# A prologue in another order and a tail in halves: one fused cross-attention and quantised FFN kernel on one core

**Profiler page.** The page is one execution under the profiler, slowest core; times in us unless marked ns, Lnnn a source line. Parts: engine busy times, 40 slices in busy tenths (PEclk is TensorE's granted clock), DMA queues, the critical chain, the costliest instruction groups (busy, mean ns, idle before and its releaser), DMA issues.

```text
span 194.9 us, 2766 instructions
## 1 busy us (share of the span) xinstructions
PE 183.9 (94%) x883; PEld 142.8 (73%) x883; DVE 152.1 (78%) x323; ACT 123.3 (63%) x257; POOL 128.3 (66%) x112
## 2 busy tenths in 40 slices
PE   8918999999999999999999999999999999998883
PEld 3704557888888889888888888888888888876431
DVE  2495657889996898499899967998999618996574
ACT  3513489767787778477876857687767476763331
POOL 6582438979989586569667595979585868740120
PEclk9975699999999999999999999999999999999999
DMA  5737701104211510151043004300000000000001
GB/s 149 231 123 211 202 35 48 55 2 118 100 22 43 170 25 0 21 176 43 0 120 113 10 2 115 113 12 0 0 20 0 3 2 0 0 0 5 0 0 47
DMA packets 10262, 11.39 MB, mean 58 GB/s; under 512 B 6080, under 2 KB 8448, under 8 KB 10248
## 3 DMA queue, kind: packets, MB, share of 16 engines
q1 hardware_dynamic: 9816, 10.90, 19.7%
q10 hardware_dynamic: 432, 0.31, 0.5%
HBM read 10.97 MB, written 0.23 MB: 57 GB/s over the span
## 4 chain that ended last, share of the span: by engine, by line
PE 81%; DVE 13%; ACT 2%; issue 1%; POOL 1%; POOLq 0%; DVEq 0%; ACTq 0%
PE p_m L901 10%; PE p_sw L917 10%; PE p_sw L922 9%; PE p_sw L918 9%; PE p_n L947 7%; PE p_n L952 7%; PE p_n L949 7%; PE p_n L940 5%; PE p_n L958 3%; DVE w L715 3%; PE p_sw L1002 2%; PE p_n L848 2%; DVE nt L1116 1%; PE p_n L966 1%; ACT silu L499 1%
## 5 line engine op out<-in xcount | busy, mean ns | idle before, releaser
L328 POOL TENSOR_TENSOR e_lo<-e_full,e_hi 125x448 fp32r<-125x448 f32 x80 | 105.7, 1332 | 34.9 <-ACT e_full L464 33.9
L598 DVE TENSOR_REDUCE chunk_max<-p_m 112x1 f32<-112x500 f32 x84 | 56.0, 672 | 16.6 <-PE p_m L901 15.8
L462 ACT ACTIVATE e_hi<-p_sw 125x448 fp32r<-125x448 f32 x80 | 43.6, 545 | 32.0 <-PE p_sw L922 31.6
L464 ACT ACTIVATE e_full<-p_sw 125x448 f32<-125x448 f32 x80 | 43.2, 540 | 0.0
L917 PE MATMUL p_sw<-q_hi,ctxT_lo 96*125 96x448 f32 x96 | 41.1, 428 | 0.0
L922 PE MATMUL p_sw<-q_hi,ctxT_hi 97*125 97x448 f32 x96 | 35.4, 369 | 0.0
L918 PE MATMUL p_sw<-q_lo,ctxT_hi 96*125 96x448 f32 x96 | 35.1, 366 | 0.0
L901 PE MATMUL p_m<-ctxT_hi,q_hi 96*112 96x500 f32 x84 | 32.4, 392 | 0.1
L947 PE MATMUL p_n<-e_hi,ctx_hi 125*128 125x448 f32 x80 | 29.5, 368 | 0.0
L952 PE MATMUL p_n<-e_lo,ctx_hi 125*128 125x448 f32 x80 | 29.3, 366 | 0.0
L949 PE MATMUL p_n<-e_hi,ctx_lo 125*96 125x448 f32 x80 | 29.1, 364 | 0.0
(11 more groups left out here) (210 smaller groups left out, 225.8 us busy)
## 6 DMA issues: line engine op xcount, KB each, us to landing
ctxT_in<-ctxT_d SPq DMA_DIRECT2D x7, 562.5 KB, 4.5
ctx_in<-ctx_d SPq DMA_DIRECT2D x8, 468.8 KB
ctx_nat<-ctx_d SPq DMA_DIRECT2D x8, 93.8 KB
ctxT_in<-ctxT_d SPq DMA_DIRECT2D x3, 187.5 KB, 2.8
q_hi<-maxima SPq DMA_DIRECT2D x28, 0.4 KB, 1.9
wqT<-wqT_d SPq DMA_DIRECT2D x2, 128.0 KB, 2.6
wout<-wout_d SPq DMA_DIRECT2D x1, 256.0 KB, 9.0
wkT<-wkT_d ACTq DMA_DIRECT2D x2, 96.0 KB, 2.3
```

The source lines that it names most:

```text
L328: pool.tensor_tensor(e_lo[:, k, :], e_full[:, k, :], e_hi[:, k, :], ALU.subtract)\
L462: act.activation(e_hi[:, k, :], p_s[n % 2][0:KT, 0:HQ], ACT.Exp, scale=SCALE)\
L464: act.activation(e_full[:, k, :], p_s[n % 2][0:KT, 0:HQ], ACT.Exp, scale=SCALE)\
L598: dve.reduce_max(chunk_max[:, c // NM, c % NM:c % NM + 1], p_mb[c % NM][0:GQ, 0:MC], AX.X)\
```

**Timings so far.**

| What | us |
|---|---|
| median of 3 runs (lowest, highest) | 197.0 (195.57, 197.77) |
| the profiled execution | 196.75 |
| its span | 194.9 |
| PE, DVE, POOL, ACT busy | 183.9, 152.1, 128.3, 123.3 |
| mean granted TensorE clock, as a share of full speed | 0.974 |
| first score matmul of the main loop starts at | 25.91 |
| last transpose of weights done, last normalisation starts at | about 174.7 |

**Reference program.**

```
q = (x @ Wq) ; k = context @ Wk ; v = context @ Wv          # x is layernormed first
attn = softmax(q k^T * SCALE) ; out = (attn v) @ Wout + bout
x = x + out
xq = fake_quant(layernorm(x))        # scale = sigmoid(clip) * max|x| / 127, over all tokens
h  = fake_quant(silu(xq @ Wg^T) * (xq @ Wu^T))              # again one maximum over all
x  = x + h @ Wd^T                                           # all three weights rounded too
```

**Change tried.**

- **DVE** casts piece 1 of `ctxT_hi` too. The Newton step and `shift_made` stand ahead of all three `first_chunk`. `q_lo` of head 5 moves to tile 1.
- **POOL** waits for `shift_made`, then casts piece 2 only, and makes `ctxT_lo` in three subtractions.
- **PE**: 2 + 2 `busy` matmuls leave (one ahead of the folding, one in it, two ahead of `first_max_chunks(0)`), 3 come in ahead of its last chunk. `first_max_chunks(2)` stands ahead of `query(0)`. The first three rows wait for three maxima and stand ahead of `query(4)`; `query(5)` moves behind the scores of tile 0.
- **ACT**: `split_q(3)` stands ahead of the copy of the rows, the cast of batch 1's first piece (`ctxT1_hi(0)`) behind `split_q(4)`, `split_q(5)` behind the exponentials of tile 0.
- **Tail**: the reciprocals of the last normalisation are taken for both halves at once (3 instead of 6). The residual of the last pair is added by a matmul with the identity, and DVE reads the sum from PSUM. Gate part 0 and its silu go in halves of 224 columns; the order of the parts is 0, 2, 1; half of part 2's product moves from POOL to DVE; the maxima of parts 0 and 2 are written as two more columns of `hh[:, 1, :]`, and one maximum over these 450 columns closes. ACT casts part 1 of `hq`. `busy` in the tail: 3, 10, 6, 11, 7 instead of 4, 10, 6, 12, 8.

```diff
@@ POOL, prologue
-            for k in range(1, NM):
-                pool.wait_ge(first_ctxT_loaded[k], 16)
-                pool.tensor_copy(ctxT_hi[0][0:C, key_piece(k)], ctxT_in[0][:, key_piece(k)]).then_inc(s.ctxT0_rest_made, 1)
-                pool.wait_ge(s.ctxT0_rest_made, k)
+            pool.wait_ge(s.shift_made, 1)
+            pool.wait_ge(first_ctxT_loaded[2], 16)
+            pool.tensor_copy(ctxT_hi[0][0:C, key_piece(2)], ctxT_in[0][:, key_piece(2)]).then_inc(s.ctxT0_rest_made, 1)
             pool.wait_ge(s.ctxT0_hi_made, 1)
-            pool.tensor_tensor(ctxT_lo[0][:, :], ctxT_in[0][:, :], ctxT_hi[0][0:C, :], ALU.subtract)\
-                .then_inc(s.first_ctxT_lo_made, 1)
+            pool.wait_ge(s.ctxT0_rest_made, 2)
+            for k in range(NM):
+                pool.tensor_tensor(ctxT_lo[0][:, key_piece(k)], ctxT_in[0][:, key_piece(k)], ctxT_hi[0][0:C, key_piece(k)],
+                                   ALU.subtract).then_inc(s.first_ctxT_lo_made, 1)
@@ ACT, prologue
-            ctxT1_hi(0)
+            split_q(3)
             row_copy(0, slice(0, 3 * GQ))
-            split_q(3)
             row_copy(1, slice(3 * GQ, HQ))
             split_q(4)
-            split_q(5)
+            ctxT1_hi(0)
@@ DVE, prologue
+            dve.wait_ge(first_ctxT_loaded[1], 16)
+            dve.tensor_copy(ctxT_hi[0][0:C, key_piece(1)], ctxT_in[0][:, key_piece(1)]).then_inc(s.ctxT0_rest_made, 1)
...
-            first_chunk(0)
             newton(dve, rstd[:, 1:PAIRS], nt[:, 1:PAIRS], veps[:, 1:PAIRS], s.ln_step, 3)
...
-            first_chunk(1)
-            first_chunk(2)
+            for k in range(NM):
+                first_chunk(k)
@@ PE, prologue
                     if g == 0:
+                        if k == 2:
+                            busy(3, p_nb[1])
                         wait_ctxT_hi(pe, 0, k)
...
-            busy(2, p_nb[1])
...
+            first_max_chunks(2)
             query(0)
-            first_max_chunks(2)
             query(1)
             first_max_chunks(3)
             query(2)
             query(3)
-            query(4)
             for g in range(G - 1):
+                if g == 0:
+                    pe.wait_ge(s.first_max_made, G - 1)
                 last = row(g)
             last.then_inc(s.row_made, 1)
-            query(5)
+            query(4)
@@ DVE, tail
+            dve.wait_ge(s.projected, PAIRS)
+            dve.bn_stats(stats2[:, :], p_x[0:TOK, 0:D]).then_inc(s.ln2_step, 1)
...
+            multiply(0, own, 1, 1)
+            multiply(0, others, 2, 1)
+            multiply(2, own, 3, 2)
+            dve.wait_ge(s.h_made, 2)
             largest(0, 0)
+            multiply(1, slice(0, ALLTOK), 4, 3)
...
+            largest(1, 2)
...
+            dve.reduce_max(hmax1[:, :], hh[:, 1, :], AX.X, apply_absolute_value=True).then_inc(s.hmax_ready, 1)
@@ ACT, tail
+            act.activation(hq[:, 1, :], h8[:, 1, :], ACT.Copy).then_inc(s.h1_quantised, 1)
```

More of the change, by code:

```diff
@@ L359, in _ @@
             pool.wait_ge(s.up2_made, 1)
-            for cols in HALVES:
-                pool.tensor_tensor(hh[0:96, 2, cols], silu[0:96, 2, cols], up2[:, cols], ALU.mult)\
-                    .then_inc(s.last_h_made, 1)
+            pool.tensor_tensor(hh[0:96, 2, HALVES[1]], silu[0:96, 2, HALVES[1]], up2[:, HALVES[1]], ALU.mult)\
+                .then_inc(s.last_h_made, 1)
         @block.scalar
@@ L468, in _ @@
                         .then_inc(s.exp_made, 2)
+                if n == 0:
+                    split_q(5)
                 if b == 0 and t < 2:
@@ L660, in normalise_last, with residual @@
                 columns(*halves[1])
[L661 to L668, removed]
+                invert()
+                for half in halves:
+                    rows(*half)
+                    scale(*half)
+            def residual(p, step):
                 if step == 0:
@@ L731, in _ @@
                             group(nb, c // NM)
+                    if b == 0 and t == 1:
+                        split_q_lo(5)
                     if b == 0 and t == 2:
@@ L765, in _ @@
             normalise_last()
-            for step in range(4):
-                residual(PAIRS - 1, step, last=True)
+            dve.wait_ge(s.projected, PAIRS)
+            dve.bn_stats(stats2[:, :], p_x[0:TOK, 0:D]).then_inc(s.ln2_step, 1)
+            dve.wait_ge(s.ln2_step, 4 * PAIRS - 3)
+            dve.bn_aggr(mv2[:, :], stats2[:, :]).then_inc(s.ln2_step, 1)
             dve.wait_ge(s.ln2_step, 4 * PAIRS - 2)
-            dve.tensor_scalar(x1_now[:, :], x1_now[:, :], mv2[:, 0:1], None, ALU.subtract).then_inc(s.xmax_step, 1)
+            dve.tensor_scalar(veps2[:, :], mv2[:, 1:2], EPS, None, ALU.add).then_inc(s.veps2_made, 1)
+            dve.tensor_scalar(x1_now[:, :], p_x[0:TOK, 0:D], mv2[:, 0:1], None, ALU.subtract).then_inc(s.xmax_step, 1)
             dve.wait_ge(s.xmax_step, 2)
@@ L851, in _ @@
             pe.wait_ge(s.filler_made, 1)
-            busy(7, p_x)
+            busy(6, p_x)
             for j in range(HP):
@@ L962, in project_last @@
             def project_last(p):
+                pe.wait_ge(s.x1_made, p)
+                pe.matmul(p_x[0:TOK, 0:D], ident[0:TOK, 0:TOK], xb[:, p, :], start=True, stop=False)
                 for h in range(H):
@@ L1053, in _ @@
                     project((b - 2) // 2)
-                if b == 0 and t in (1, 2):
+                if b == 0 and t < 3:
                     query(5 + t)
@@ L1076, in _ @@
                       start=True, stop=True)
-            busy(4, p_mb[1])
+            busy(3, p_mb[1])
             project_last(PAIRS - 1)
@@ L1091, in _, with gate, up @@
             pe.wait_ge(s.x1T_copied, 1)
-            pe.wait_ge(s.x_quantised, 1)
-            for f, (f0, fn) in enumerate(FT):
+            def gate(f):
+                f0, fn = FT[f]
                 pe.matmul(g_banks[f][0:fn, 0:ALLTOK], wgT[:, f0:f0 + fn], xq[:, :], start=True, stop=True)\
                     .then_inc(s.gate_made, 1)
+            def up(f):
+                f0, fn = FT[f]
                 pe.matmul(u_banks[f][0:fn, 0:ALLTOK], wuT[:, f0:f0 + fn], xq[:, :], start=True, stop=True)\
                     .then_inc(s.up_made, 1)
-            busy(12, p_o[1])
+            for k, cols in enumerate(HALVES):
+                pe.wait_ge(s.x_quantised, k + 1)
+                pe.matmul(g0_banks[k][:, cols], wgT[:, 0:128], xq[:, cols], start=True, stop=True).then_inc(s.gate_made, 1)
+            up(0)
+            gate(2)
+            for k in (1, 0):
+                last = pe.matmul(u2_banks[k][0:96, HALVES[k]], wuT[:, 256:F], xq[:, HALVES[k]], start=True, stop=True)
+            last.then_inc(s.up_made, 1)
+            gate(1)
+            up(1)
+            pe.wait_ge(s.silu_made, 1)
+            busy(11, p_s[0])
             pe.wait_ge(s.hmax_ready, 1)
```

111 lines of the change are left out of this document (55 added, 56 removed).

**Predicted.** PE alone was taken to bound the loop, leaving gains in the 26 us prologue (Newton locked by POOL, then a fallen clock) and the 20 us tail: 196.75 - 9.2 - 1.4 = 186.2 us, range 184.8 to 189.6.

**Outcome.** The kernel now needs 4.9% less time.

| | before | after |
|---|---|---|
| median (range, executions) | 196.82 us (195.57 to 197.77, 4) | 187.18 us (186.96 to 190.04, 4) |
| profiled execution: its time, its span | 196.75, 194.9 | 186.96, 185.1 |
| ratio to before, 95% interval | | 0.951, 0.944 to 0.958 |

The account below looks back on a forecast made before the run.

Parts of the forecast that it names:

- Rival A: The forecast as worked out: 186.2 us, own range 184.9 to 187.6; chance 0.70.
- The lock: Prologue: Newton's DVE instructions, blocked by POOL's SBUF reads, take 0.16 each once freed; shift_made at 8.6, before 13.94.
- the thing that I had set against the forecast: Prologue: DVE's second cast (0.42) could block POOL's power, pushing it to 7.9 and the result 0.3 us later.
- PE up to the first scores: Prologue: PE at full clock, no gap over 0.4 us; first scores at about 16.5 against 25.98, 9.4 less.
- Given back: ACT, first tiles: ctxT1_hi(0) ahead of tile 0's exponentials and split_q(5) ahead of tile 1's lose 0.2 us.
- The loads: Batch 2's context, issued at 20.00, lands at 24.5, wanted at 25.5; ACT waiting for it would show the prediction wrong.
- rival D: Earlier loop meets late transfers or engine exclusion, such as batch 2's context at 26.5: 2 to 4 us, 189; chance 0.07.
- The tail: Behind the last tile: normalisation and residual together -0.67, FFN -0.44, last casts -0.3; in all -1.4 us.
- Normalisation: Tail: one set of reciprocals less (0.59) on the first half's path; projection at 176.95 instead of 177.38, -0.43 us.
- Up to the maximum of x: Tail: residual sum leaves the path (-0.33), but ten fillers remain, so 0.24 counts; with normalisation -0.67 us.
- FFN: Tail: first gate part in halves, closing maxima of 0.5 and 0.6; ready at 188.27 instead of 188.71, -0.44 us.
- Rival B: Clock falls at about 10.5 in PE's short waits between 8 and 11; 6 us do 3 us of work: 189.3; chance 0.11.

Follow-up runs that it names:

- experiments 1 and 3: 1 is lock_off; 3 is the changed kernel with DVE's first chunk maximum ahead of Newton again and without POOL's wait for shift_made: 191.67 us.
- after_again: The changed kernel unchanged, run again beside the others: 187.28 us.
- gap_filled: The kernel before with 18 more filler matmuls on PE in the gap where it waits for xn, lock kept: 193.75 us.
- experiment 2: The same run as gap_filled: the kernel before with 18 filler matmuls more while PE waits for xn: 193.75 us.
- lean_warm: lean with eight start fillers in place of six and one behind the first folding: 187.47 us, one of six executions at 190.71.
- after_warm: The changed kernel with eight start fillers in place of six and one behind the first folding: 187.18 us.
- lock_off: The kernel before with one wait more, POOL's subtraction of ctxT_lo waits for shift_made: 190.12 us.
- lean: The changed kernel with ctxT1_hi(0) between ACT's row copies, query 5's split ahead of tile 1's chunk, one tail filler less at two places: 189.84 us.
- query_first: The changed kernel with the first query ahead of the chunks of g = 2 again: 189.18 us.
- no_pool_wait: The changed kernel without POOL's wait for shift_made; POOL waits for DVE's cast of piece 1 instead: 189.76 us.

**Why the prediction was right, and where it was short.**

Rival A, the forecast itself, came true. By its own steps:

- **The lock**: right. The shift was forecast at 8.6 and came at 8.56; experiments 1 and 3 show the cause. POOL's power ran from 6.56 to 7.43, and the second cast's data landed at 7.41, so the cast (7.43) did not overlap it. That was luck: in after_again the second cast ran from 7.14 to 7.56, over the end of the power, and the power took 1.10 us instead of 0.87:

```profile
6.49 1.10 POOL L299 TENSOR_TENSOR rstd<-veps,minus_half 112x3 f32<-112x3 f32 x1 [1.76 <-DVE veps L554]
```

  So the thing that I had set against the forecast is real, at 0.2 us, but not for the whole of the two instructions: a cast that lies wholly inside the power (6.97 to 7.39 in the changed kernel, 6.90 to 7.32 in gap_filled) took its usual 0.42, and the power 0.87 and 0.86. The shift came at 8.45 in after_again all the same, since its second piece had landed earlier.
- **DVE's chain**: right within 0.2 us (maxima forecast at 10.8, 12.4, 14.1, ending at 15.8; they ran at 10.64, 12.27, 13.89, ending at 15.6).
- **PE up to the first scores**: 9.4 forecast, 9.16 measured. The pitch was right (0.68 in the chain for the chunks of g = 3, 1.32 for two queries), but where the pipeline is entered anew more is paid: the chunks of g = 2 took 0.91, not 0.7, and `query(4)` 0.83, not 0.65. These two entries were the mis-sized terms.
- **The clock**: full throughout, as forecast, and its share of the gain is 3.0 us between the profiled executions, 2.5 by the medians (experiment 2).
- **Given back**: 0.2 forecast, 0.32 measured at the last normalisation (9.16 to 8.84). 0.14 of it is `ctxT1_hi(0)` ahead of tile 0's exponentials: it ends at 18.20 on ACT. In `lean_warm`, where it stands elsewhere, the first exponentials follow the first scores after 0.99 us, not 1.35, but the first matmul with the context after 5.50, not 5.57; hardly anything of it reached the end. The other part is that the query behind tile 0's scores is not wholly free. I had taken its move as a plain gain and looked for the loss on ACT alone.
- **The loads**: wrong, without a price. The context of batch 2 was forecast to be issued at 20.00, to land at 24.5 and to be wanted at 25.5, with 1 us to spare. It was issued at 21.15, ACT was ready for it at 26.05 and had it at 26.89, 0.84 us late. That is rival D's condition almost to the letter (26.5, 1 us too late), but not its price of 2 to 4 us: PE did not wait, and the loop took 143.53 us against 143.60. The prediction took ACT's wait for a loss of time, and so its own sign of being wrong was too strict; the slack between ACT and PE at this point was not in its working.
- **The tail, 1.4 forecast, 0.97 measured**: the weakest step. *Normalisation*: 0.43 forecast, 0.18 measured. Of the two sets of reciprocals one left, but those that stay invert 14 columns and take 0.76 for three, not 0.59, and they wait for both transposes; DVE ends with the first half at 168.31, and PE, whose fillers were done, starts at 168.36. I had priced the wider instruction like the narrow one. *Up to the maximum of x*: 0.67 together, 0.51 measured; DVE was done at 172.42 and the ten fillers at 172.55, so that term, with the fillers as bound, held. *FFN*: 1.11 by there, 0.78 measured: besides the 0.16 carried along, the maxima behind the last product took 1.25, not 1.1. *Last casts*: 0.3 forecast, 0.19 measured.

The sum: 0.36 short in the prologue and 0.43 in the tail give 9.81 instead of 10.6. Rival B, a clock that falls in the pauses from 8 to 11, did not happen. A loss of its size (3 us) did, by another way: TensorE's rate did not fall, it rose late, and I had counted the fillers for the fall alone. By its size it stands behind the 190.04 in the list, though that execution has no trace, and it would explain why the range of the measured times is lopsided.

No version clearly beats the changed kernel. after_warm has the same median and none of its four executions above 187.63; four executions cannot tell that from luck with one in eight.

**What to carry to other kernels.**

Look for small DVE instructions with two SBUF inputs beside long POOL work: if an instruction on three columns takes as long as POOL's, put it ahead of POOL's by a wait, since cutting POOL's work into pieces only makes each DVE instruction wait for a piece. A short stall on the path can cost twice, once as the wait and once as a clock that falls while TensorE is idle (4.1 and 3.0 us between the profiled executions here); fill the gap to see how much is which. Count the fillers ahead of the first real matmul as part of the design, and judge an edit in a prologue by several executions and by the timeline of the first ten microseconds, not by one time.

**What the hardware showed beyond that.**

- TensorE's rate at the start: half at first (0.45 us a filler of 512 columns, later 0.23), full from some point between 3.7 and 6.1 us in eleven profiled executions and only from 12 to 13.5 us in three. The record of the granted clock showed full in both cases. The cost was some 3 us.
- A DVE cast of 96x500 numbers (0.42 us) that lay wholly inside POOL's power of 112x3 numbers did not lengthen it (0.86 in lock_off and gap_filled); where the second cast lay over its end, the power took 0.99 to 1.14 and ended 0.03 to 0.05 behind the cast (after_again, lean, lean_warm, query_first). A cast that began only 0.13 ahead of that end did not move it (no_pool_wait).
- The lock held against a one-input POOL cast too: in no_pool_wait a Newton instruction waited 0.4 us for it. Maxima that DVE reads from PSUM ran at their usual 1.71 beside POOL's three subtractions.
- Reciprocals of 32x14 numbers took 0.76 for three, of 32x7 numbers 0.59; an ACT cast of 128x448 from int8 to bf16 took 0.58.
